# Four stacked adapter layers: first layer run two batches ahead, three buffers per gathered weight, results stored from ScalarE's queue

**Trace summary.** How to read it: one execution, slowest core, us unless ns; L and a number is a source line. 1 busy time by engine, 2 the same in 40 slices (tenths; PEclk the granted TensorE clock), 3 DMA queues, 4 the chain that set the end, 5 groups by cost and what they waited for, 6 DMA issues and landing times.

```text
span 157.8 us, 2442 instructions
## 1 busy us (share of the span) xinstructions
PE 141.7 (90%) x700; PEld 107.1 (68%) x700; DVE 106.8 (68%) x176; ACT 95.4 (60%) x148; POOL 71.1 (45%) x48
## 2 busy tenths in 40 slices
PE   6599999999968829999997999999979999998893
PEld 6478868777832617857886588668965887684571
DVE  0460675699568599669646998597478994898721
ACT  3453855475496677667837757975566488557310
POOL 5423030085353943994380308980910369705000
PEclk9955999999999995999999999999999999999999
DMA  5888699999969999999999999999999981010011
GB/s 167 256 256 276 218 193 261 240 256 303 181 231 224 185 186 214 219 372 297 188 313 172 252 199 284 386 225 232 255 219 246 276 299 69 17 49 0 0 69 68
DMA packets 34035, 32.94 MB, mean 209 GB/s; under 512 B 2214, under 2 KB 27814, under 8 KB 32998
## 3 DMA queue, kind: packets, MB, share of 16 engines
q1 hardware_dynamic: 33808, 32.51, 87.3%
q0 software_dynamic: 144, 0.27, 0.8%
q10 hardware_dynamic: 70, 0.00, 0.0%
HBM read 30.68 MB, written 2.10 MB: 208 GB/s over the span
## 4 chain that ended last, share of the span: by engine, by line
PE 71%; DVE 12%; ACT 5%; issue 5%; DMA 3%; POOL 2%; SPq 1%; ACTq 0%; DVEq 0%; POOLq 0%
PE ps L850 12%; PE ps L780 12%; PE ps L773 8%; PE ps L774 8%; PE ps L775 8%; PE ps_xt L735 7%; DMA base_raw<-_L_cond_base_weight_dram 3%; PE ps_wt L719 2%; DVE x_lo L552 2%; DVE w_t L561 2%; PE ps_wt L729 2%; PE ps_lora L788 2%; DVE w_lo L581 2%; DVE m L611 2%; PE ps_lora L787 2%
## 5 line engine op out<-in xcount | busy, mean ns | idle before, releaser
L356 POOL TENSOR_TENSOR w_lo<-w_t,w_hi 128x1024 fp32r<-128x1024 f32 x22 | 52.0, 2387 | 33.1 <-ACT w_hi L418 33.0
L850 PE MATMUL ps<-m,x_t 128*128 128x512 f32 x56 | 26.9, 605 | 2.6 <-DVE m L611 2.1
L368 POOL TENSOR_TENSOR b_stack<-b_t,b_stack 32x512 fp32r<-32x512 f32 x8 | 12.4, 1556 | 35.1 <-ACT b_stack L442 35.1
L552 DVE TENSOR_TENSOR x_lo<-ps_xt,x_hi 128x512 fp32r<-128x512 f32 x24 | 16.3, 688 | 17.2 <-ACT x_hi L407 17.1
L418 ACT ACTIVATE w_hi<-w_t 128x1024 fp32r<-128x1024 f32 x24 | 24.3, 1047 | 3.5 <-DVE w_t L561 3.5
L611 DVE TENSOR_TENSOR m<-ps_wt,w_t 128x512 f32<-128x512 f32 x32 | 21.1, 666 | 2.0 <-ACT ps_wt L459 1.9
L561 DVE STREAM_TRANSPOSE w_t<-w_own 128x512 f32<-128x512 f32 x32 | 20.5, 678 | 0.0
L735 PEld LDWEIGHTS ps_xt<-ident,x_n 128*128 128x128 f32 x128 | 16.3, 161 | 6.0 <-issue 3.9
L735 PE MATMUL ps_xt<-ident,x_n 128*128 128x128 f32 x128 | 20.2, 285 | 0.1
L850 PEld LDWEIGHTS ps<-m,x_t 128*128 128x128 f32 x56 | 9.7, 190 | 12.9 <-issue 8.3
L407 ACT ACTIVATE x_hi<-ps_xt 128x512 fp32r<-128x512 f32 x24 | 14.1, 596 | 5.6 <-PE ps_xt L735 5.4
(11 more groups left out here) (100 smaller groups left out, 242.7 us busy)
## 6 DMA issues: line engine op xcount, KB each, us to landing
w_own<-in_L_cond_weight_dram SPq DMA_DIRECT2D x48, 256.0 KB, 7.8
base_raw<-in_L_cond_weight_dram SPq DMA_DIRECT2D x16, 256.0 KB, 9.3
mask_own<-in_mask_Bx4096x_ik_dram SPq DMA_DIRECT2D x4, 1024.0 KB, 9.8
w_raw<-in_mask_Bx4096x_ik_dram SPq DMA_DIRECT2D x4, 1024.0 KB, 8.3
x_n<-in_x_dram SPq DMA_DIRECT2D x8, 256.0 KB, 8.1
out_dram<-y_n SPq DMA_DIRECT2D x7, 256.0 KB, 8.8
base_raw<-_L_cond_base_weight_dram SPq DMA_DIRECT2D x4, 256.0 KB, 5.0
w_raw<-in_L_cond_W_dram SPq DMA_DIRECT2D x4, 256.0 KB, 6.1
```

The lines of the kernel that those rows point to most:

```text
L356: nc.gpsimd.tensor_tensor(lo[:, a:e], t_[:, a:e], hi[:, a:e].bitcast(F32), ALU.subtract).then_inc(lo_ok, 1)
L552: nc.vector.tensor_tensor(xl(l, b)[:], xt_bank(l)[:], xh(l, b)[:].bitcast(F32), ALU.subtract).then_inc(x_lo_ok[l], 1)
L850: last = nc.tensor.matmul(layer3_bank(b), x3_t[b % 2][:, c], m3[b % 2][:, c], start=(c == 0), stop=(c == C - 1))
```

**Starting point.**

| what | value |
|---|---|
| median of 3 runs | 159.54 us (159.12 to 160.62) |
| profiled execution | 159.92 us, its span 157.8 us |
| TensorE busy | 141.7 us, 90% of the span |
| VectorE busy | 106.8 us, 68% |
| ScalarE busy | 95.4 us, 60% |
| GpSimd busy | 71.1 us, 45% |
| moved by DMA | 32.94 MB, mean 209 GB/s |

**Reference program.**

```python
# x: 8 batches x 128 rows x 512 features, float32
r = einsum('bsd,od->bso', x, base_weight) + base_bias          # layer 0
h = einsum('bsd,brd->bsr', x, lora_A_w[ids_lora])              # rank 16
x = x + r + einsum('bsr,bor->bso', h, lora_B_w[ids_lora])
x = x + einsum('bsi,boi->bso', x, w1[ids_w1])                  # layer 1, a 512x512 weight per batch
x = x + einsum('bij,bkj->bik', x, w2[ids_w2])                  # layer 2, a 512x512 weight per batch
sign = 2 * mask - 1                                            # mask: 8 x 512 x 512, int32
x = x + einsum('bsi,oi->bso', x, W3) + b3 + coeff[b] * einsum('bsi,bio->bso', x, sign)   # layer 3
```

**Modification.**

- Step t of the loop (now t = 4 to 7) runs layer 0 of batch t, layer 1 of t-2, layer 2 of t-3 and layer 3 of t-4; layer 0 of batches 0 to 3 is in the prologue, some of it in halves, and the tail holds two layer-1, three layer-2 and four layer-3 products.
- `w1_raw` and `w2_raw` have three buffers each, `x1_n` and `x2_n` two; `x3_t` has one.
- `ROWS` is (0, 3) in place of (0, 4, 6). All rests of turned weights are on GpSimd; VectorE took two of them before.
- The first adapter factors of several batches lie side by side in `a_raw` and are transposed in three groups in place of eight; a copy per batch on ScalarE and one on VectorE spread them into `lora_at`.
- ScalarE's queue loads the factors of batches 0 to 3 and stores the results of batches 0 to 3.
- PSUM banks are dealt out anew, in the prologue and in the tail; layer 2 of the last batch puts its weight into `base_hi` and `base_lo`.

```diff
-        ROWS = (0, 4, 6)
+        ROWS = (0, 3)
+    GROUPS = (range(0, 2), range(2, 4), range(4, NB))
-        w1_raw = [w1_own[:], base_raw[:].rearrange("p c (k j) -> p (c k) j", j=P)]
+        w1_raw = [w1_own[0][:], base_raw[:].rearrange("p c (k j) -> p (c k) j", j=P), w1_own[1][:]]
-        w2_own = [sb(f"w2_own{s}", [P, KB, P]) for s in range(2)]
+        w2_own = [sb(f"w2_own{s}", [P, KB, P]) for s in range(3)]
...
         def layer0_bank(b):
-            return flat(ps_wt[1]) if b == 2 else ps_20[:]
+            return flat(ps_wt[1]) if b == 1 else ps_20[:]
...
         # SyncE
-            for t in range(3, LAST):
+            for t in range(4, LAST):
                 load_x(t + 1)
-                load_lora(t + 1)
-                load_w2(t)
-                load_mask(t - 1)
-                load_w1(t + 1)
-                store_y(t - 3)
+                load_b(t + 1)
+                load_w2(t - 1)
+                load_mask(t - 2)
+                load_w1(t)
...
         # ScalarE
+            def store_y(b):
+                act.wait_ge(y_ok, b + 1)
+                act.dma_start(out[b], y_n[b % 2][:]).then_inc(y_st[b % 2], 16)
...
-            for t in range(3, NB):
+            for t in range(4, NB):
                 x_round(0, t)
                 a_round(t)
...
+                store_y(t - 4)
...
         # TensorE
-            def a_turn(b):
-                pe.wait_ge(a_ld[b % 2], 16 * (b // 2 + 1))
+            def a_turn(g):
+                pe.wait_ge(a_ld[g], 16 * len(GROUPS[g]))
+                part = at_part(g)
                 for c in range(C):
-                    last = nc.tensor.transpose(ps_at[:, c, :], a_raw[b % 2][:, c * P:(c + 1) * P], ident[0:R, 0:R])
+                    last = nc.tensor.transpose(ps_at(g)[:, c, :], a_raw[part, c * P:(c + 1) * P], ident[part, part])
                 last.then_inc(a_tp, 1)
...
+            layer0_half(1, 0)
             pe.wait_ge(ones_ok, 1)
-            first_layer0()
...
+            layer0_half(1, 1)
...
+            layer0_half(2, 0)
             layer1(0)
+            h_products(2)
+            x0_turn(3)
+            layer0_half(2, 1)
+            lora_bias(2)
+            x2_turn(0)
+            units_turn(as_loaded(w2_raw[0]), W2, lambda k: (w2_rows_ld[k], 16))
             a_turn(2)
             x1_turn(1)
             layer2(0)
-            units_turn(w3_raw, W3, lambda k: (w3_diag_ok, k + 1), range(0, C // 2))
-            layer1(1, lambda: x3_turn(0))
-            units_turn(w3_raw, W3, lambda k: (w3_diag_ok, k + 1), range(C // 2, C))
+            units_turn(w3_raw, W3, lambda k: (w3_diag_ok, k + 1))
+            layer1(1)
+            layer0_half(3, 0)
+            h_products(3)
+            x3_turn(0)
+            layer0_half(3, 1)
+            lora_bias(3)
             x2_turn(1)
-            for t in range(3, NB):
+            for t in range(4, NB):
                 x0_turn(t)
-                a_turn(t)
-                row_turn(t - 1, 3)
-                layer3(t - 3)
-                x1_turn(t - 1)
-                layer2(t - 2)
-                layer1(t - 1)
-                row_turn(t, 0)
-                layer0(t, lambda: (x3_turn(t - 2), row_turn(t, 1)))
-                x2_turn(t - 1)
-                row_turn(t, 2)
-            layer3(LAST - 2)
+                row_turn(t - 2, 3)
+                layer3(t - 4)
+                x1_turn(t - 2)
+                layer2(t - 3)
+                layer1(t - 2)
+                row_turn(t - 1, 0)
+                layer0_half(t, 0)
+                h_products(t)
+                x3_turn(t - 3)
+                row_turn(t - 1, 1)
+                layer0_half(t, 1)
+                lora_bias(t)
+                x2_turn(t - 2)
+                row_turn(t - 1, 2)
+            layer3(LAST - 3)
+            x1_turn(LAST - 1)
+            layer1(LAST - 1)
             x1_turn(LAST)
+            layer2(LAST - 2)
+            x2_turn(LAST - 1)
+            x3_turn(LAST - 2)
+            layer3(LAST - 2, range(0, C // 2))
+            layer1(LAST)
             layer2(LAST - 1)
-            layer1(LAST, lambda: x3_turn(LAST - 1))
-            layer3(LAST - 1, [0])
             x2_turn(LAST)
-            layer3(LAST - 1, [1])
+            layer3(LAST - 2, [C - 2])
+            x3_turn(LAST - 1)
+            layer3(LAST - 2, [C - 1])
             layer2(LAST)
-            layer3(LAST - 1, [2])
+            layer3(LAST - 1, range(0, C // 2))
             x3_turn(LAST)
-            layer3(LAST - 1, [3])
+            layer3(LAST - 1, range(C // 2, C))
             last_layer3()
```

More of the change, by code:

```diff
@@ L25, in adapter_chain @@
     KB = D // Q
-    assert S == P and D == P * C and 2 * R == Q and R * C <= P
+    assert S == P and D == P * C and 2 * R == Q and NB * R == P
+    GROUPS = (range(0, 2), range(2, 4), range(4, NB))
     ctx = ExitStack()
@@ L43, in adapter_chain @@
         coeff_neg = sb("coeff_neg", [P, NB])
-        bias0 = sb("bias0", [1, D])
-        bias0_hi = sb("bias0_hi", [1, D], F32R)
-        bias0_lo = sb("bias0_lo", [1, D], F32R)
+        bias_part = sb("bias_part", [2 * Q, D], F32R)
+        bias0_hi, bias0_lo = (bias_part[n * Q:n * Q + 1] for n in range(2))
         bias3 = sb("bias3", [P, D])
@@ L55, in adapter_chain @@
         m3 = [sb(f"m3_{s}", [P, C, D]) for s in range(2)]
-        w1_own = sb("w1_own", [P, KB, P])
-        w1_raw = [w1_own[:], base_raw[:].rearrange("p c (k j) -> p (c k) j", j=P)]
-        w2_own = [sb(f"w2_own{s}", [P, KB, P]) for s in range(2)]
-        w2_raw = [w2_own[s][:] for s in range(2)]
+        w1_own = [sb(f"w1_own{s}", [P, KB, P]) for s in range(2)]
+        w1_raw = [w1_own[0][:], base_raw[:].rearrange("p c (k j) -> p (c k) j", j=P), w1_own[1][:]]
+        w2_own = [sb(f"w2_own{s}", [P, KB, P]) for s in range(3)]
+        w2_raw = [w2_own[s][:] for s in range(3)]
         w1_t = sb("w1_t", [P, C, D])
@@ L68, in adapter_chain @@
         mask_raw = [mask_own[:], w3_raw[:].bitcast(I32)]
-        a_raw = [sb(f"a_raw{s}", [R, D]) for s in range(2)]
+        a_raw = sb("a_raw", [NB * R, D])
+        at_hi = sb("at_hi", [P, C, NB * R], F32R)
+        at_lo = sb("at_lo", [P, C, NB * R], F32R)
         lora_at = sb("lora_at", [P, C, 3, 2 * R], F32R)
@@ L78, in adapter_chain @@
         x0_n = [sb(f"x0_n{s}", [P, D]) for s in range(2)]
-        x_n = [None] + [sb(f"x{l}_n", [P, D]) for l in range(1, 4)]
+        x1_n = [sb(f"x1_n{s}", [P, D]) for s in range(2)]
+        x2_n = [sb(f"x2_n{s}", [P, D]) for s in range(2)]
+        x3_n = sb("x3_n", [P, D])
         x0_hi = [sb(f"x0_hi{s}", [P, C, S], F32R) for s in range(2)]
@@ L83, in adapter_chain @@
         x_lo = [None] + [sb(f"x{l}_lo", [P, C, S], F32R) for l in range(1, 3)]
-        x3_t = [sb(f"x3_t{s}", [P, C, S]) for s in range(2)]
+        x3_t = sb("x3_t", [P, C, S])
         y_n = [sb(f"y_n{s}", [P, D]) for s in range(2)]
+        bias_raw = y_n[1][0:1]
         ps_31 = ps("ps_31", [P, D])
@@ L92, in adapter_chain, with ps_at, group_of, at_part @@
         ps_h = ps_lora[0:3 * 2 * R, 0:S]
-        ps_at = ps_lora[:, S:S + C * R].rearrange("p (c r) -> p c r", c=C)
+        def ps_at(g):
+            n = len(GROUPS[g]) * R
+            return ps_lora[:, S:S + C * n].rearrange("p (c r) -> p c r", c=C)
+        def group_of(b):
+            return sum(b >= g.start for g in GROUPS) - 1
+        def at_part(g):
+            return slice(GROUPS[g].start * R, GROUPS[g].stop * R)
         ids_ld = [sem(f"ids{k}_ld") for k in range(3)]
@@ L105, in adapter_chain @@
         x_ld = [sem(f"x_ld{s}") for s in range(2)]
-        a_ld = [sem(f"a_ld{s}") for s in range(2)]
+        a_ld = [sem(f"a_ld{g}") for g in range(len(GROUPS))]
         b_ld = [sem(f"b_ld{s}") for s in range(2)]
-        w1_ld = [sem(f"w1_ld{s}") for s in range(2)]
-        w2_ld = [sem(f"w2_ld{s}") for s in range(2)]
+        w1_ld = [sem(f"w1_ld{s}") for s in range(3)]
+        w2_ld = [sem(f"w2_ld{s}") for s in range(3)]
         mask_ld = [sem(f"mask_ld{s}") for s in range(2)]
@@ L213, in features, with rows, w2_part @@
             return t.rearrange("p (q c j) -> p q c j", c=C, j=Q)
+        def rows(l, b):
+            return (x0_n[b % 2], x1_n[b % 2], x2_n[b % 2], x3_n)[l]
         def stored(l, b):
             if turned(l, b):
-                return x_n[l][:].rearrange("p (c q j) -> p q c j", c=C, j=Q)
-            return features(x_n[l][:])
+                return rows(l, b)[:].rearrange("p (c q j) -> p q c j", c=C, j=Q)
+            return features(rows(l, b)[:])
+        def w2_part(b, hi):
+            if b == LAST:
+                return base_hi if hi else base_lo
+            return w2_hi if hi else w2_lo
         def as_loaded(raw):
@@ L260, in load_w1 @@
                     sp.wait_ge(unit_tp, BASE + C)
-                elif b == 2:
+                elif b == 3:
                     sp.wait_ge(unit_tp, W1 + C)
-                elif b - 2 in ROWS:
-                    sp.wait_ge(row_tp, C * rows1(b - 2))
-                else:
```

(192 more changed lines are left out.)

328 lines of the change are left out of this document (165 added, 163 removed).

**Outcome.** New time over old: 1.084, so slower.

The changed kernel took 174.83 us (median of 4 runs, 171.36 to 176.26) against 159.35 us before. The ratio is 1.084 with a 95% interval of 1.077 to 1.091: 8.4% slower. The profiled run, of 171.36 us, is the fastest of the four, and its span is 169.1 us against 157.8.

The account below looks back on a forecast made before the run. TensorE was taken to bound the loop; work taken off it and holes filled gave 1.75 + 2.7 + 1.7 + 2 = 8.2 us, so 151.3 us. With some 1.7 us held back, the forecast was 153.0 us, range 148.5 to 158.0.

Parts of the forecast that it names:

- The tail: Behind the loop, TensorE idle for 3.8 us in the last 18; interleaving batches should fill about half, 2 us won.
- Work taken from TensorE in the loop: Loop: five adapter-factor transposes leave, 1.75 us; one batch fewer turned from rows, with one of two waits, 2.7 us.
- the rule: Loop: TensorE is busy for all 16.00 us from 64 to 80 us, so only its work or holes count.
- The rival that the tail is long since no layer 0 is left to fill its waits: Tail, rival in the follow-up forecasts: missing layer 0 costs the time whatever the order, 170 us or more; no chance given.
- The hole in the prologue: From 48 to 64 us TensorE has a 4.4 us hole; layer 0 of batch 3 as filler wins 1.7 us.
- The reserve of 1.7 us for new holes: Held back from the sum since GpSimd takes every rest and the tail has no layer 0 as filler.
- The strongest way to the other side: VectorE-bound prologue and longer tail, layer 3 waiting on `m3` and one `x3_t`: 9 us holes, 161 us; slower 0.09.
- Nothing for the moved stores and third buffers: Loop: stores' waits on SyncE, 28.2 us, hold back loads, but never-idle TensorE does not wait for them: 0 us.

**Why the prediction was wrong.**

I forecast 153.0 us and the kernel took 174.83. The sum had four terms: two for work taken from TensorE in the loop, one for a hole in the prologue, one for the tail. The tail's failed and is the main cause: the tail lost 11.3 us that are not moved work, 7.1 of which went away when the order of its weights was mended and GpSimd's last rests were cut.

- **Work taken from TensorE in the loop (forecast 4.45 us): right.** Five transposes of adapter factors and one batch of row turns with its wait were to go. From the close of layer 0 of batch 4 to that of batch 7, three steps of the loop, the kernel took 49.38 us before and 45.56 after, 3.8 us less. Three of the five transposes (1.05 us) and all four turns (1.76 us) lie in these steps, and the waits of the turns fell from 1.9 to 1.3 us. TensorE was busy for all of the stretch from 80 to 96 us, and there the rule held that its work is the time.
- **The tail (forecast: 2 us won by interleaving batches): wrong, and the main cause of the loss.** From the close of layer 0 of batch 7 to the end the kernel took 25.8 us before and 47.4 after; 10.3 us of that is TensorE's work that the lead of two batches moves there, and 11.3 us is lost, 7.6 in waits and 3.7 in products at half clock. Two things were wrong in the step. The term looked at TensorE's order alone, and the idle time that it was to fill was hardly there. With layer 0 two batches ahead, three gathered weights (layer 1 of batch 7, layer 2 of batches 6 and 7) are prepared after the last layer 0, where it had been one (layer 2 of batch 7), each time with half of one more; and all their rests are on GpSimd at 2.36 us for each half. VectorE had taken one of these before. One buffer for the turned weight of layer 2 makes VectorE wait for GpSimd, and fixed queues make the sums for TensorE wait behind VectorE's and ScalarE's weights. With the tail's order mended and the factors' transposes moved the tail took 46.0 us and the kernel 166.0; with GpSimd's last six rests cut to 32 of 512 columns as well, 40.3 and 160.8 us, level with the kernel before (ratio 0.9993). The same cut in the kernel before won 0.5%. As to the idle time: of the 3.8 us in the old kernel's last 18 us, 2.7 lie behind TensorE's last product, which ends at 155.10 us, and 0.9 in front of it, in two waits (timeline of TensorE and, last, a row of the chain, before):

```profile
143.13 1.12 PE L850 MATMUL ps<-m,x_t 128*128 128x512 f32 x2 [0.46 <-ACT x_t L412]
...
147.04 1.19 PE L780 MATMUL ps_wt<-w_hi,x_lo 128*128 128x512 f32 x4 [0.47 <-DVE x_lo L552]
...
153.36 1.74 PE ps_wt L860 x8
```

- **The rival that the tail is long since no layer 0 is left to fill its waits** does not account for most of the loss: the kernel at 160.8 us has no layer 0 in its tail either, and of the 11.3 us 7.1 went with order and rests. The other 4.2 us are mostly waits of TensorE for sums, rests and copies from one layer to the next, which this rival would explain; no run tested it.
- **The hole in the prologue (forecast: 1.7 us won): wrong, 3.8 us were lost in the profiled run** (1.7 and 4.9 in two more executions with the same prologue). I expected layer 0 of batch 3 to fill a hole. It was done by 56 us, and the wait that made the hole, TensorE's for VectorE's rest of layer 1's input of batch 2, opened behind it all the same, 2.90 us in place of 3.70, with products at half clock behind it as before. Two new waits came in front: 3.98 us for ScalarE's rounding of layer 0's weight, which now starts behind the transfers that ScalarE issues, and 5.75 us for adapter factors that are not needed until the loop. I had not followed where in the load queue those factors stand, nor what the loads on ScalarE's queue hold up. With the transposes of the factors moved to the loop's edge the kernel took 168.9 us, and over three profiled executions of each kind layer 0 of batch 4 closed 2.6 us earlier on average; two waits of 1.7 and 1.8 us for VectorE and ScalarE opened in that place. What the other two waits cost by themselves is open.
- **The reserve of 1.7 us for new holes, since GpSimd takes every rest and no layer 0 is left in the tail:** the first of these was the right worry, and against 11.3 us for the tail the reserve was far too small. The strongest way to the other side named the tail and the prologue, at 161 us, but with layer 3's sums and its one buffer of x3 as the cause; what bound most were the rests of layers 1 and 2.
- **Nothing for the moved stores and third buffers: nothing seen against it,** though no run tested them alone, and the loads moved to ScalarE's queue along with the stores were not free (above). One reading in that step was wrong: of the old kernel's 28.2 us of waits for stores, 24.9 stand behind SyncE's last load, issued at 126.72 us, and hold back none; the third, 3.3 us, stands before that load only. SyncE waits 29.2 us for results after the change, all behind its last load, and TensorE was busy for 16.00 of 16 us in the loop.

The half clock can make a wait cost more than its length. In the tail 7.8 us of waits were followed by 3.7 us of slower products. The Trainium skill, in "TensorE: Matmul & The Clock Gate" (What's actually happening), says that the array runs at 1.2 GHz when it has been idle and 2.4 GHz when busy. The trace agrees: the granted clock was 0.62 from 40 to 48 us, behind the wait of 5.75 us, 0.76 from 140 to 158 us, behind those of the tail, and 1.00 from 80 to 96 us, where TensorE did not wait.

**What to carry to other kernels.**

Where one engine never idles in a loop, work taken off it comes off the time, as the 3.8 us did here. Running one stage further ahead moves work of the other stages into the tail: count there what every helper engine must still do after the filler is used up, with its buffers and in its queue's order, not only what the busiest engine does. Before filling an idle stretch, look whether work still stands behind it. And put a transfer's consumer into an in-order queue where it is needed, not where it fits.

**What the hardware showed that I had not expected.**

SyncE can take long over the issue of one load, with no wait that the profile shows. The first of four 32 KB loads of adapter factors took 4.43 us to issue, a later one 0.33, with the loads of weights and a mask just issued ahead of it. Why is not shown. The chain of the changed kernel:

```profile
28.36 1.51 SPq L296
...
30.63 4.43 SPq L274
...
35.81 0.33 SPq L274
...
37.96 2.88 DMA a_raw<-in_L_cond_lora_A_w_dram
```

The new copy on VectorE that spreads the adapter factors takes 0.25 to 0.26 us where GpSimd is idle, and 1.46 us once, in front of TensorE's wait of 2.90 us, with GpSimd at work on rests until 63.25 us (56.12 + 7.13); the copy ends at 63.36. Timelines of VectorE and GpSimd of the changed kernel:

```profile
56.12 7.13 POOL L404 TENSOR_TENSOR w_lo<-w_t,w_hi 128x1024 fp32r<-128x1024 f32 x3 [1.38 <-ACT w_hi L469]
61.90 1.46 DVE L669 CAST lora_at<-at_lo 128x192 fp32r<-128x192 f32 x1
...
79.51 0.25 DVE L669 CAST lora_at<-at_lo 128x192 fp32r<-128x192 f32 x1
```

The Trainium skill, in "SBUF — State Buffer" (Who interferes with whom), says that some copies and casts of VectorE take a port pair shared with GpSimd, and that whoever comes second is blocked for the whole instruction. This copy's 1.46 us agrees with that. So do the three others that met a rest: they took 0.94, 0.25 and 0.40 us and ended at 37.54, 95.89 and 110.46 us, each about 0.1 us after a rest ended (37.42, 95.76 and some 110.34). No run here tested it by itself.
